# Self-attention, first chunk: order of value copies, low parts, queries and row statistics

## What was changed

In the first chunk: ScalarE copies value tiles 0 and 1 in pair 0, and tile 2 in pair 1, ahead of the transposed probabilities; before, after them. VectorE takes the low part of pair 0's probabilities in pair 1, behind the query of head 4, instead of at the end of pair 0. In pair 2 the copy of query 7 goes ahead of the two low parts of the attention output. In pair 3 the order becomes that of the other chunks (one low part between shift and sum, the next query behind the scaling), and the key copy of group 3 goes ahead of query 8. The statistics of chunk 1 move from pair 0 to pair 3, those of chunk 2 from pair 4 to pair 7, and those of chunk 3 from pair 6 to pair 0 of the second chunk. On GpSimd the inverse roots that use them are issued later, the first one behind the sum across partitions. No computation is added or left out.

```diff
--- before.py
+++ after.py
@@ -511,17 +511,17 @@
                         inv_root(1, 0, 4)
 
             pool.wait_ge(p1_s, TILES)
-            inv_root(1, 1, 6)
             pool.wait_ge(s_abs, 2 * CHUNKS)
             nc.gpsimd.partition_all_reduce(wtot[:, :, :].rearrange("p w c -> p (w c)"),
                                            wabs[:, :, :].rearrange("p w c -> p (w c)"),
                                            P, ADD_ALL).then_inc(s_tot, 1)
+            inv_root(1, 1, 6)
 
             pool.wait_ge(s_scale, 1)
             for i, (src, (dst,), which) in enumerate(mlp_pieces):
                 n, b = N_ATT + i, (N_ATT + i) % 2
-                if i == 2 or i == 4:
-                    inv_root(1, 1 + i // 2, 6 + i // 2)
+                if i == 6 or i == 8:
+                    inv_root(1, i // 2 - 1, i // 2 + 4)
                 pool.wait_ge(s_piece[b], 16 * (n // 2 + 1))
                 st = stage[:, b, :]
                 nc.gpsimd.tensor_scalar(st, st, winv[:, which:which + 1], 1.0,
@@ -805,12 +805,17 @@
                         round_unit(2 * c - 3)
                     if i == 2 and c >= 2:
                         evacuate_unit(2 * c - 3)
+                    if first and i < 2:
+                        v_front(c, 2 * i)
+                    if first and i == 0:
+                        v_front(c, 1)
                     act.wait_ge(p2_pT, c * PAIRS + i + 1)
                     nc.scalar.copy(pT2_hi[:, i // 2 % 2, :, (i % 2) * P:(i % 2 + 1) * P],
                                    bank(2).rearrange("p (t n) -> p t n", t=CT)
                                    ).then_inc(p2_ph, 1)
-                    if i < 2:
+                    if i < 2 and not first:
                         v_front(c, 2 * i)
+                    if i < 2 and not (first and i == 0):
                         v_front(c, 2 * i + 1)
                     if i == PAIRS - 2 and more:
                         h_front_2(c + 1)
@@ -1129,7 +1134,7 @@
                 for i in range(PAIRS):
                     n = c * PAIRS + i
 
-                    filled = first and i < 4
+                    filled = first and i < 3
                     if first and i == 0:
                         add_cross(CHUNKS - 1, CT - 1)
                     dve.wait_ge(p2_s, n + 1)
@@ -1145,6 +1150,8 @@
                         evacuate_q(c, 2 * i + 2)
                     if first and i == 0:
                         evacuate_q(c, 2 * i + 3)
+                    if first and i == 1:
+                        probs_low(c, 0)
                     dve.wait_ge(p2_e, n + 1)
                     nc.vector.tensor_reduce(small[:, 5, 0:CB], sc, AX.X, ALU.add).then_inc(p2_rs, 1)
                     dve.wait_ge(p2_rs, 2 * n + 1)
@@ -1152,17 +1159,19 @@
                     dve.wait_ge(p2_rs, 2 * n + 2)
                     nc.vector.tensor_tensor(sc, sc, per_head(small[:, 6, 0:CB], SQ),
                                             ALU.mult).then_inc(p2_p, 1)
+                    if first and i == 3:
+                        evacuate_k(c, 3)
                     if i < PAIRS - 1 and not filled:
                         evacuate_q(c, 2 * i + 2)
                     elif i == PAIRS - 1 and more:
                         evacuate_k(c + 1, 0)
-                    if first and i == 3:
-                        evacuate_k(c, 3)
+                    if first and i == 2:
+                        evacuate_q(c, 2 * i + 3)
                     for b, g, s in weighted:
                         if filled:
                             o_low(b, g, s, 0)
                         o_low(b, g, s, 1)
-                    if i < PAIRS - 1 and not (first and i == 0):
+                    if i < PAIRS - 1 and not (first and i % 2 == 0 and i < 3):
                         evacuate_q(c, 2 * i + 3)
                     if first and i == 2:
                         evacuate_k(c, 2)
@@ -1174,7 +1183,6 @@
                         v_low(c, 2 * i)
                     if i == 0 and first:
                         v_low(c, 1)
-                        probs_low(c, i)
                     elif i == 1 and first:
                         probs_low(c, i)
                         v_low(c, 3)
@@ -1188,17 +1196,13 @@
                         probs_low(c, i)
                     if i == 0 and c >= 2:
                         unit_factors(2 * c - 3)
-                    if first and i == 0:
+                    if first and i == 3:
                         new_rows_stats(1, 5)
-                    if first and i == 4:
-                        new_rows_stats(2, 6)
                     if first and i == 5:
                         weight_scales()
                     if more and i == PAIRS - 3:
                         dve.wait_ge(s_rstd, 6 + c)
                         normalise(1, c + 1, p2_hn)
-                    if first and i == PAIRS - 2:
-                        new_rows_stats(3, 7)
                     if i == PAIRS - 3 and not first:
                         centre_unit(2 * c - 2)
                     if i == PAIRS - 2 and not first:
@@ -1210,6 +1214,10 @@
                         evacuate_k(c + 1, 3)
                         evacuate_q(c + 1, 0)
                         evacuate_q(c + 1, 1)
+                    if first and i == PAIRS - 1:
+                        new_rows_stats(2, 6)
+                    if c == 1 and i == 0:
+                        new_rows_stats(3, 7)
                     if i == PAIRS - 1 and not first:
                         centre_unit(2 * c - 1)
```

## The computation

```python
x = x + _L0_xattn_ref(_layernorm(x), ctx_512, Wq, Wkv_expand, Wout)   # causal, 16 heads of 16
x = x + _L0_attn_ref(_layernorm(x), Wq, Wk, Wv, Wo)
x = x + _L0_ffn_ref(x, norm_w, w_gv, w_out)      # RMSNorm, ternary weights, 8-bit activations

# _L0_attn_ref
q = (x @ Wq).reshape(b, n, 16, 128).transpose(0, 2, 1, 3)
k = (x @ Wk).reshape(b, m, 4, 128).transpose(0, 2, 1, 3)
v = (x @ Wv).reshape(b, m, 4, 128).transpose(0, 2, 1, 3)
q = q * cq + rotate_half(q) * cq
k = k * ck + rotate_half(k) * ck
attn = softmax(einsum('bhnd,bhmd->bhnm', q, repeat(k, 4)) * 128 ** -0.5)
out = einsum('bhnm,bhmd->bhnd', attn, repeat(v, 4)).transpose(0, 2, 1, 3).reshape(b, n, 2048) @ Wo
```

## Baseline

| | |
|---|---|
| time, median of 3 runs | 497.5 us (496.71 to 497.58) |
| profiled execution: its time, its span | 497.04 us, 495.2 us |
| TensorE matmul (PE) busy | 472.8 us, 95% |
| VectorE (DVE) busy | 388.7 us, 78% |
| ScalarE (ACT) busy | 212.1 us, 43% |
| GpSimd (POOL) busy | 198.6 us, 40% |
| chain that ended last | PE 81%, DVE 11%, ACT 3%, issue 2% |
| mean granted TensorE clock | 0.996 of full speed |

### One profiled run, no edit

How to read it: one execution, slowest core, us unless ns; L and a number is a source line. 1 busy time by engine, 2 the same in 40 slices (tenths; PEclk the granted TensorE clock), 3 DMA queues, 4 the chain that set the end, 5 groups by cost and what they waited for, 6 DMA issues and landing times.

```text
span 495.2 us, 11135 instructions
## 1 busy us (share of the span) xinstructions
PE 472.8 (95%) x4640; PEld 383.3 (77%) x4640; DVE 388.7 (78%) x808; ACT 212.1 (43%) x332; POOL 198.6 (40%) x190
## 2 busy tenths in 40 slices
PE   8799999999799999999999999999999999997896
PEld 3576767777577898888898888888888989764564
DVE  5777787775776996778897677899687898699985
ACT  4666565643353231332323333233133323457895
POOL 4333445260000099999740400032400014437896
PEclk9999999999899999999999999999999999999999
DMA  4734343420240001122000000000000000000112
GB/s 117 196 59 139 65 102 71 126 87 1 77 159 0 1 23 44 44 62 56 3 1 1 2 1 1 1 1 1 2 1 1 1 1 1 1 1 23 43 44 66
DMA packets 21346, 20.15 MB, mean 41 GB/s; under 512 B 9136, under 2 KB 17200, under 8 KB 21296
## 3 DMA queue, kind: packets, MB, share of 16 engines
q1 hardware_dynamic: 20832, 18.98, 13.9%
q10 hardware_dynamic: 464, 0.46, 0.3%
HBM read 15.76 MB, written 2.10 MB: 36 GB/s over the span
## 4 chain that ended last, share of the span: by engine, by line
PE 81%; DVE 11%; ACT 3%; issue 2%; DMA 1%; POOL 1%; ACTq 0%; SPq 0%; DVEq 0%; POOLq 0%
PE psum L1233 10%; PE psum L1235 9%; PE psum L1234 9%; PE psum L391 7%; PE psum L1495 7%; PE psum L1590 7%; PE psum L1482 6%; PE psum L1497 6%; PE psum L1499 6%; PE psum L1299 3%; PE psum L1321 3%; DVE hid L1075 3%; PE psum L1389 2%; PE psum L1525 2%; DVE rowf L1080 2%
## 5 line engine op out<-in xcount | busy, mean ns | idle before, releaser
L1495 PE MATMUL psum<-wo_hi,oT_hi 128*128 128x256 f32 x256 | 77.4, 302 | 0.0
L710 ACT CAST oT_hi<-psum 128x512 fp32r<-128x512 f32 x64 | 34.4, 590 | 96.0 <-PE psum L1482 96.0
L1497 PE MATMUL psum<-wo_lo,oT_hi 128*128 128x256 f32 x256 | 72.0, 281 | 0.0
L1499 PE MATMUL psum<-wo_hi,oT_lo 128*128 128x256 f32 x256 | 72.0, 281 | 0.0
L485 POOL TENSOR_TENSOR rstd<-veps,power 128x4 f32<-128x4 f32 (+1 forms) x11 | 13.8, 1255 | 114.0 <-DVE mv L855 114.0
L809 ACT CAST pT_hi<-psum 128x512 fp32r<-128x512 f32 x32 | 18.8, 587 | 86.1 <-PE psum L391 86.1
L907 DVE TENSOR_TENSOR qT_sb<-psum,cosq 128x512 f32<-128x512 f32 x64 | 43.8, 684 | 10.8 <-PE psum L1235 10.7
L1233 PE MATMUL psum<-hT_hi,wq_hi 128*128 128x512 f32 x128 | 51.3, 401 | 0.8 <-DVE v_lo L1011 0.8
L1495 PEld LDWEIGHTS psum<-wo_hi,oT_hi 128*128 128x128 f32 x256 | 48.1, 188 | 4.6
L1234 PE MATMUL psum<-hT_hi,wq_lo 128*128 128x512 f32 x128 | 50.1, 391 | 0.0
L1235 PE MATMUL psum<-hT_lo,wq_hi 128*128 128x512 f32 x128 | 50.1, 391 | 0.0
(11 more groups left out here) (159 smaller groups left out, 1146.4 us busy)
## 6 DMA issues: line engine op xcount, KB each, us to landing
stage<-a_wq SPq DMA_DIRECT2D x8, 256.0 KB, 4.1
stage<-a_wo SPq DMA_DIRECT2D x8, 256.0 KB, 2.9
wgv<-f_wgvT SPq DMA_DIRECT2D x4, 512.0 KB, 3.8
stage<-f_wgvT SPq DMA_DIRECT2D x8, 256.0 KB, 2.6
out<-xres SPq DMA_DIRECT2D x16, 128.0 KB, 1.7
xres<-x SPq DMA_DIRECT2D x3, 512.0 KB, 5.1
kbd<-kraw SPq DMA_DIRECT2D x48, 32.0 KB, 2.2
wdown<-f_woutT SPq DMA_DIRECT2D x4, 256.0 KB, 4.4
```

Source lines behind the costliest of these rows:

```text
L710: nc.scalar.copy(o_rows(oT_hi, s, e), bank(4 + e).rearrange("p (t h q) -> p t h q", t=2, h=GH)).then_inc(p2_oh, 1)
L1495: nc.tensor.matmul(y, oT_hi[:, s, h, cs], wo_hi[:, a, :], start=a == 0 and t % 2 == 0, stop=False, skip_group_check=True)
L1497: nc.tensor.matmul(y, oT_hi[:, s, h, cs], wo_lo[:, a, :], start=False, stop=False, skip_group_check=True)
L1499: last = nc.tensor.matmul(y, oT_lo[:, s, h, cs], wo_hi[:, a, :], start=False, stop=a == AH - 1, skip_group_check=True)
```

## Forecast, written ahead of the run

TensorE was taken to bound the kernel. Waits of 4.95 us plus 1.5 us of clock, less 0.5 us of remaining waits and 0.2 us of leftovers, gave 5.75 us off 497.5: 491.7 us, between 490.4 and 494.2.

## Timing with the edit

The kernel now needs 1.0% less time.

| | before | changed |
|---|---|---|
| time, median | 497.54 us (496.71 to 497.82, 4 runs) | 492.41 us (491.6 to 492.8, 4 runs) |
| ratio | | 0.990, 95% interval 0.9887 to 0.9913 |
| profiled execution: time, span | 497.04 us, 495.2 us | 492.26 us, 489.6 us |

A forecast was written before the change was run, and what follows sets the result against it.

The forecast's parts named there:

- The mechanism of the waits: First chunk of self-attention: TensorE waits four times for VectorE, 0.81, 2.12, 1.04 and 0.98 us, 4.95 us to win.
- The clock term: Behind the 2.12 us wait, clock 0.72 over 130 to 136 us: 1.5 us counted for matmuls at the lower level.
- the won time reaches the end: Behind the first chunk TensorE is full, so what is won there reaches the kernel's end; no separate size.
- each part closes its own waits: First chunk: value copies first let query 4 be projected some 0.8 us earlier; reordered pairs 2 and 3 close both later waits.
- The two waits expected to be left in pair 1: Pair 1 keeps two short waits, for its scaled probabilities and for query 5, 0.5 us together.
- The statistics in pair 3: Pair 3: the statistics, about 2 us, delay pair 4's shift, but its transposes have that time.
- The feared way to a slower kernel: Value tile 2 behind the second weight sum, or pair 3's statistics: new 2 us wait, about 499 us; slower 0.04.
- One reading: Statistics in the first chunk's pair 0: the 1.06 us row is three quarters of their VectorE time.

## Review

### Why the prediction was right, and which of its terms were off

The prediction was 491.7 us, between 490.4 and 494.2; measured were 492.41 us. The main cause is that TensorE, which bounds the kernel, hardly waits for VectorE any more in the first chunk of self-attention, since VectorE and ScalarE now do what TensorE needs next ahead of the row statistics and of low parts that nothing waits for yet: four waits of 4.95 us in all became two of 0.57 us. That is 4.4 of the 5.6 us by which the profiled span fell; the medians fell by 5.1 us. The mechanism of the waits held. The clock term did not, and that the sum came out only 0.7 us from the measured time is in part luck: without the clock it would have been 4.25 us, so 493.3 us.

- **That the won time reaches the end** held. Self-attention, measured in the trace from the first maximum over scores to the last, went from 297.7 to 291.5 us, and the span from 495.2 to 489.6 us. All of it is won in pairs 0 to 3 of the first chunk: from the scores of pair 0 to those of pair 4, TensorE took 39.17 us before (117.42 to 156.59) and 33.01 us in the changed kernel (117.13 to 150.14), 6.2 us less. From the first maximum of the second chunk to the last one, both take 219.4 us, so the statistics moved behind the first chunk cost nothing there.
- **That each part closes its own waits** was shown by putting parts back and by making them alone. With the statistics alone moved, the 2.12 us wait for query 4 went, the waits of 0.81, 1.04 and 0.98 us stayed, and the kernel took 494.17 us, 0.6% less than before: the largest part. With the value copies put back alone, the 0.81 us wait was there again and self-attention 0.9 us longer. With the old order in pairs 2 and 3 alone, the waits of 1.04 and 0.98 us were there again and self-attention was 1.8 us longer. These three sum to 3.1 + 0.9 + 1.8 = 5.8 of the 6.2 us. The remaining 0.4 us (0.2 us when the starts are taken to hundredths) is not assigned; the move of the probabilities' low part was not tried alone.
- **Parts overlap in pair 1.** The statistics' 2 us there are worth 3.1 us when they alone are moved (2 us of it the wait, 1.1 us the clock fall behind it in the profile of before), but 1.4 us when they are put back into the changed kernel (493.16 us), because early value copies leave VectorE time for a part of them. The prediction did not need this split.
- **The two waits expected to be left in pair 1, 0.5 us together,** measured 0.22 us, one wait only. A wait of 0.35 us for key group 3 in pair 3 was not forecast. Together they are 0.57 us, so the term held in size, not in place.
- **The statistics in pair 3** cost nothing, as predicted: they delay what stands behind them on VectorE, but by less than their own 2 us. Pair 4's maximum starts 1.89 us after the start of pair 4's scores on TensorE (152.03 against 150.14 us) where it was 1.20 us before (157.79 against 156.59 us), so 0.7 us later. Pair 4's transposes follow the scores after 6.30 us in both kernels, and no wait of TensorE opens.
- **The feared way to a slower kernel**, value tile 2 held up behind a late weight slice, did not open: ScalarE was through with that slice's sum at 130.15 us (130.3 forecast), and copied tile 2 at 130.70 us, when TensorE had it ready.
- **One reading was off and harmless.** The prediction called the 1.06 us row three quarters of the statistics' VectorE time. In the kernel before they take from 128.52 to 130.52 us, so that row is about half. The sum does not use it.
- **The clock term, 1.5 us, was the step that failed in size.** It was read from one execution and counted as certain. With the kernel before and nine matmuls that nothing needs put into the long wait, the profiled execution had a clock of 1.00 and self-attention 1.1 us shorter, so a fall costs about 1.1 us, not 1.5. And it does not happen each time: the median gained by the filler was 0.5 us, with an interval of the ratio of 0.9982 to 1.0005. Over 34 executions of the kernel before, 14 had a mean clock of 0.999 or more and spans of 493.6 to 494.5 us, 18 had 0.996 or 0.997 and 494.8 to 495.9 us, and 2 had 0.992 or 0.993 and 496.2 and 496.4 us. The changed kernel has falls too: three of its four executions had a clock of 0.997. At like clock its spans are 5.3 us shorter: 489.9 us at 0.997, where the 18 executions of before at 0.996 or 0.997 have a mean of 495.3 us. Its one execution at 0.999 has 489.1 us, against a mean of 494.0 us in the 14. So the clock term gave next to nothing to the medians: a typical execution of either kernel has a fall. In the profile of the changed kernel the fall lies in the feed-forward phase, and gives back 0.9 us.

A window of the changed kernel (its granted clock, 0.83, is the third number from the end) and its timeline of TensorE show that last point:

```profile
440.00:450.00 10.00, 7.69 (x50) 4.54 (x52) 8.83 (x29) 6.38 (x11) 6.26 (x9) 0.83 0.08 27
```

```profile
442.25 3.19 PE L1533 MATMUL psum<-wgv,uT_sb 128*128 128x512 bf16 x7 [2.44 <-DVE hid L1080]
```

Of the same place in the kernel before:

```profile
448.44 1.89 PE L1525 MATMUL psum<-wgv,uT_sb 128*128 128x512 bf16 x8 [2.06 <-DVE hid L1075]
```

The group of matmuls behind the wait takes 3.19 us instead of 1.89 us. The wait is likely the same in both, 2.06 us: the changed kernel's row has 7 matmuls where the other has 8, and if the record of the first one is missing from the trace, the idle time shown is too long by that matmul. The feed-forward stretch itself tells what the fall took: it is 55.8 or 55.9 us in the five profiled kernels in which the clock stayed up there, and 56.5 to 56.8 us in the three in which it fell.

Balanced in the trace: self-attention 6.2 us less, of which 4.4 us waits, 1.1 us clock, and 0.7 us that the wait rows do not show; then 0.9 us back in the feed-forward phase, and 0.3 us less ahead of self-attention, which makes the 5.6 us of the two spans. Part of the 0.7 us is how idle time is counted. In the profile of before, the last matmul ahead of the 2.12 us wait started at 130.08 us and the next at 132.58 us, 2.50 us apart where 0.23 us is usual: 2.27 us lost, and 2.12 shown, since a matmul's modelled end comes 0.39 us after its start. The rest of the 0.7 us is open.

### What to carry to other kernels

When a bounding engine has a few short waits in one stage, read from each wait back to what stood in front of the releasing instruction in its engine's own order; moving independent work (statistics here, 2 us) from the pair where the releaser is late to one where it has room won its full length when done alone, and 1.4 us beside the earlier value copies. Expect the parts of such a change to overlap, and judge parts by the traces' waits, since differences under 1 us drown in intervals that reach 0.12% to 0.22% to either side (0.6 to 1.1 us). Time that a low granted clock took in one profile is worth only its share of executions: look at the clocks of all runs before counting it.

### What the runs showed of the hardware

- The granted clock of TensorE falls in some executions of a kernel and not in others. In the profile of the kernel before it was down (0.72 over 130 to 136 us, matmuls 0.43 us apart, the lower of its two levels of 1.2 and 2.4 GHz) behind a wait of 2.12 us. It stayed up behind waits of 0.8 to 1.5 us in the first chunk of all profiles. In the feed-forward phase all eight profiled kernels have a wait of 2.06 to 2.44 us at the same place; behind it the clock fell in three and stayed at 1.00 in five. Whether the order of the first chunk has a part in that is not shown. With ScalarE's order alone changed it fell behind 2.06 us, where the kernel before, with the same wait of 2.06 us, kept 1.00. The row of the kernel in which it fell is this:

```profile
447.02 3.25 PE L1530 MATMUL psum<-wgv,uT_sb 128*128 128x512 bf16 x8 [2.06 <-DVE hid L1080]
```

- The Trainium skill, "TensorE: Matmul & The Clock Gate", section "What's actually happening", says that how many matmuls run at the lower clock at a kernel's start varies from run to run of one kernel. The runs here show variation of that kind later in the kernel, in falls from the higher clock: mean clocks from 0.992 to 1.000 over 34 executions of one kernel, with spans 493.6 to 496.4 us.
- A wait row understates what a wait took by about 0.15 us for these matmuls (2.27 us lost by their starts, 2.12 us in the row).
